# Feed-forward units of the previous image laid out over the whole image instead of six per attention head

**Profiler page.** One profiled execution on the slowest core, in us unless ns is written; L12 is line 12 of the kernel. 1 busy time (PEld: TensorE's weight loads), 2 busy tenths in 40 slices (PEclk: granted clock), 3 DMA queues, 4 the chain that ended last, 5 costly groups with the idle time before them and its releaser, 6 DMA issues.

```text
span 7197.5 us, 107815 instructions
## 1 busy us (share of the span) xinstructions
PE 6318.9 (88%) x34224; PEld 4365.3 (61%) x34224; DVE 3956.4 (55%) x8392; ACT 3349.9 (47%) x5590; POOL 1520.6 (21%) x1572
## 2 busy tenths in 40 slices
PE   4789989899898998988989898898989989889898
PEld 3456656666566665666656566565666656666566
DVE  6555465554745546465464655546555465554642
ACT  2344545445364444635445454454544545444464
POOL 1012122221222112221212212212212122221223
PEclk9778889898898988989889898898989889898898
DMA  1000000000000000000000000000000000000000
GB/s 52 5 8 6 11 7 3 11 8 11 5 3 11 8 11 5 5 9 7 11 5 11 7 3 11 5 11 7 3 11 8 11 5 3 11 8 11 5 5 5
DMA packets 24158, 62.04 MB, mean 9 GB/s; under 512 B 5074, under 2 KB 5972, under 8 KB 23508
## 3 DMA queue, kind: packets, MB, share of 16 engines
q1 hardware_dynamic: 23508, 54.02, 2.5%
HBM read 41.42 MB, written 12.58 MB: 8 GB/s over the span
## 4 chain that ended last, share of the span: by engine, by line
PE 69%; DVE 19%; issue 6%; ACT 5%; DMA 0%; POOL 0%; DVEq 0%; SPq 0%; ACTq 0%; POOLq 0%
PE h_ps L1064 11%; PE front_ps L1064 9%; DVE xs L623 9%; PE front_ps L1115 6%; PE front_ps L1290 6%; PE front_ps L1212 5%; PE front_ps L1274 5%; PE h_ps L1261 4%; PE front_ps L1303 3%; PE front_ps L1192 2%; PE front_ps L1230 2%; PE front_ps L1195 2%; DVE mx L718 2%; PE y_ps L1093 1%; PE y_ps L1089 1%
## 5 line engine op out<-in xcount | busy, mean ns | idle before, releaser
L811 POOL TENSOR_TENSOR h_lo<-h_raw,h_hi 128x512 fp32r<-128x512 f32 x768 | 1068.5, 1399 | 3952.5 <-ACT h_hi L894 3949.2
L1064 PE MATMUL h_ps<-ffn_in,w 128*128 128x512 f32 x3840 | 1083.9, 421 | 86.5 <-DVE mx L718 48.4
L1064 PEld LDWEIGHTS h_ps<-ffn_in,w 128*128 128x128 f32 x3840 | 761.2, 203 | 300.2 <-DVE mx L718 71.3
L893 ACT ACTIVATE h_raw<-h_ps,b 128x512 f32<-128x512 f32 x768 | 529.5, 690 | 662.3 <-PE y_ps L1094 483.5
L718 DVE TENSOR_REDUCE mx<-h_ps 128x1 f32<-128x512 f32 (+3 forms) x1152 | 590.1, 553 | 351.9 <-PE h_ps L1261 282.6
L904 ACT ACTIVATE probs<-front_ps 128x512 f32<-128x512 f32 (+3 forms) x1152 | 505.7, 489 | 506.9 <-PE front_ps L1277 358.5
L623 DVE SCALAR_TENSOR_TENSOR xs<-x_pad,conv_w,xs 128x1024 f32<-128x1024 f32 (+1 forms) x512 | 671.6, 1312 | 18.3
L485 DVE SCALAR_TENSOR_TENSOR y_ps<-y_ps,b,gate_rows 128x512 f32<-128x512 f32 x256 | 181.3, 754 | 664.1 <-PE y_ps L1094 664.1
L894 ACT ACTIVATE h_hi<-h_ps,b 128x512 fp32r<-128x512 f32 x768 | 526.1, 685 | 0.0
L904 ACT ACTIVATE att<-front_ps 128x512 f32<-128x512 f32 x384 | 229.6, 598 | 619.7 <-PE front_ps L1212 619.7
L1290 PE MATMUL front_ps<-probs,v_tok 128*32 128x512 f32 (+3 forms) x2304 | 493.2, 506 | 0.0
(11 more groups left out here) (224 smaller groups left out, 11717.5 us busy)
## 6 DMA issues: line engine op xcount, KB each, us to landing
x_raw<-x_dram SPq DMA_DIRECT2D x16, 512.0 KB, 4.0
x_raw<-x_dram SPq DMA_DIRECT2D x32, 256.0 KB, 4.7
x_res<-x_dram SPq DMA_DIRECT2D x16, 512.0 KB, 3.9
out_dram<-acc SPq DMA_DIRECT2D x32, 256.0 KB, 2.0
x<-group_mean_dram SPq DMA_DIRECT2D x16, 256.0 KB, 2.8
x_res<-x_dram SPq DMA_DIRECT2D x16, 256.0 KB, 4.5
out_dram<-acc SPq DMA_DIRECT2D x32, 128.0 KB, 2.3
w_raw<-w_dram SPq DMA_DIRECT2D x4, 768.0 KB, 4.8
```

Of the source, the lines that this page charges most:

```text
L811: p.tensor_tensor(h_lo[:, u % 2, :], h_raw[:, u % 2, :], h_hi[:, u % 2, :].bitcast(F32), ALU.subtract).then_inc(S["h_lo_ready"], 1)
L893: s.activation(h_raw[:, u % 2, :], up_ps(u), ACT.Gelu, bias=b1[:, col:col + 1])
L1064: last = mm(dst, l, r, start=start and i == 0, stop=stop and i == 4)
```

**Old kernel.**

- time, median of 3 runs: 7199.67 us (7197.36 to 7200.39)
- the profiled execution's own time: 7199.43 us
- its span in the trace: 7197.5 us
- TensorE matmul busy (PE): 6318.9 us, 88%
- VectorE busy (DVE): 3956.4 us, 55%
- ScalarE busy (ACT): 3349.9 us, 47%
- GpSimd busy (POOL): 1520.6 us, 21%
- mean granted TensorE clock: 0.882 of full speed
- chain that ended last: PE 69%, DVE 19%, issue 6%, ACT 5%

**Task.**

```python
x = x + conv_ssm(gn(x))        # in_proj, 3x3 depthwise conv, silu, chunked scan (8 chunks of 128 tokens),
                               # layer norm, * z, out_proj
t = t + attention(ln_t(t))     # 6 heads of 32, causal, output projection Wo
t = t + ffn(ln_t(t))           # 4 experts, top 2 by softmax gate, all computed:
#   h = gelu(x @ w1[e] + b1[e])          (192 -> 768)
#   y = h @ w2[e] + b2[e]                (768 -> 192)
#   out = sum_e gate[e] * y[e]
```

**Patch.** The units of blocks 2 to 7 are laid out anew: 12 units (12 to 23) between the chunk loop and the first head, 3 per head (24 to 41), 6 (42 to 47) around the output projection. Blocks 0 and 1 stay. The engines' queues follow: GELUs, `gate_row` and `add_outputs` go to the places that match. The maxima of head 0 use the four `front_ps` banks in place of the two `h_ps` banks. The transposes `t2t`, from which `acc` is begun, go behind the gate's matmuls, since `acc` is now in use until block 7 is added; the gate's small tiles get their own memory, and the stores of the two halves are issued apart.

```diff
@@ banks
-        add(("max", 0, k), 4 + k % 2, "dve")
+        add(("max", 0, k), k % 4, "dve")
@@ VectorE
                 split_low("split1", qkv_in)
+                if experts:
+                    add_outputs(it, 2)
...
                 maxima(0)
+                if experts:
+                    add_outputs(it, 3)
...
-                    if experts:
-                        add_outputs(it, 2 + h)
+                    if experts and h % 2 == 1:
+                        add_outputs(it, 4 + h // 2)
...
                 split_low("split3", ffn_in)
+                if experts:
+                    add_outputs(it, 7)
@@ ScalarE
+                gelus(12)
                 for c in range(CH):
                     out_of(("yt", c), y_tok[:, c, :], bank(("yt", c))[:, 0:D_INNER])
                 root(0)
+                gelus(13, 14)
...
+                    gelus(15 + n)
...
                 root(1)
+                gelus(18)
                 split_high("split1", qkv_in)
+                gelus(19)
...
-                    for u in units[:2]:
+                    for u in units[:1]:
...
                 split_high("split2", qkv_in)
-                act.wait_ge(S["out_sent"], prev(it, "out_sent", 64))
+                gelus(42, 43, 44, 45)
+                root(2)
+                gelus(46, 47)
+                if experts:
+                    gate_row(it, 7)
+                split_high("split3", ffn_in)
...
-                start_sum(0)
-                root(2)
-                start_sum(1)
-                split_high("split3", ffn_in)
                 act.wait_ge(S["gate_in"], at(it, "gate_in", 1))
                 s.activation(gt[:, 1], gt[:, 0], ACT.Exp).then_inc(S["gate_exp"], 1)
+                start_sum(0)
+                start_sum(1)
@@ TensorE
+                def piece(ups=(), downs=(), row=None):
+                    if experts:
+                        for u in ups:
+                            up(it, u)
+                        for u in downs:
+                            down(it, u)
+                        if row is not None:
+                            gate_row(it, row)
+                piece(ups=[12])
                 ... (yt)
+                piece(ups=[13, 14], downs=[12])
                 for n in range(HALVES):
                     ... (yn)
+                    piece(ups=[15 + n], downs=[13 + n])
                 ... (x1)
+                    if c == CPH - 1:
+                        piece(ups=[17], downs=[15], row=2)
+                piece(downs=[16, 17])
+                piece(ups=[18])
                 split("split1", t1n, "t1n_ready")
+                piece(ups=[19])
                 ... (queries_keys of head 0)
+                piece(ups=[20], downs=[18])
                 ... (v)
+                    if c == CPH - 1:
+                        piece(ups=[21], downs=[19])
+                piece(ups=[22], downs=[20])
                 for k in range(len(PIECES)):
+                    if k == 4:
+                        piece(ups=[23], downs=[21], row=3)
                     unshifted(0, k)
+                piece(downs=[22, 23])
                 for h in range(AH):
-                    for u in units[:2]:
-                        unit(it, u)
+                    a, b, c3 = of_head(h)
+                    piece(ups=[a])
                     ... (neg_max, nm, gathered, queries_keys)
-                    for u in units[2:]:
-                        unit(it, u)
+                    piece(ups=[b], downs=[a])
+                    piece(ups=[c3], row=4 + h // 2 if h % 2 == 1 else None)
                     ...
-                        if experts and p == 0:
-                            finish(it, 2 + h)
+                        if p == 0:
+                            piece(downs=[b, c3])
...
                 split("split2", o_tok)
+                piece(ups=[42])
                 ... (t2, with piece(ups=[43]) after its fourth chunk)
-                ... (t2t transposes)
+                piece(ups=[44], downs=[42])
+                piece(ups=[45], downs=[43])
+                piece(ups=[46], downs=[44])
+                piece(ups=[47], downs=[45], row=7)
                 split("split3", t2n, "t2n_ready")
+                piece(downs=[46, 47])
                 ... (gate)
+                ... (t2t transposes)
```

More of the change, by code:

```diff
@@ L129, in psum_plan @@
     for n in range(HALVES):
-        add(("t2t", n, 0), 2 * n, "act")
-        add(("t2t", n, 1), 2 * n + 1, "act")
-    for n in range(HALVES):
         add(("split3", n, 0), 0, "dve")
@@ L135, in psum_plan @@
     add(("gate",), 2, "dve")
+    for n in range(HALVES):
+        for b in range(2):
+            add(("t2t", n, b), (3, 0, 1, 2)[2 * n + b], "act")
     return fills
@@ L149 @@
 BLOCKS = HALVES * EXPERTS
-assert BLOCKS == 2 + AH and len(PIECES) == len(TPIECES)
+PER_HEAD = HT // 2
+FIRST_HEAD = 4 * HT
+assert FIRST_HEAD + AH * PER_HEAD == UNITS - HT and len(PIECES) == len(TPIECES)
 def hybrid_block(nc, images, ins, out):
@@ L210, in hybrid_block @@
         da_t = sb("da_t", [P, CH, NH])
-        gn_st = x1[:, 2, P:P + 24].rearrange("p (s n k) -> p s n k", s=2, n=2)
         da_rep = x1[:, 5:7, :].rearrange("p a b -> p (a b)")
@@ L217, in hybrid_block @@
         dt_tmp = x1[:, 0:2, :].rearrange("p a (b h) -> p (a b) h", h=NH).rearrange("p (k c) h -> p k c h", c=CH)
-        gt = x1[:, 2, 0:P].rearrange("p (k c e) -> p k c e", c=CH, e=EXPERTS)
-        gt4 = x1[:, 3:5, 0:P].rearrange("p k (c e) -> p k c e", c=CH)
         group_mean = x1[:, 5:8, :].rearrange("p a b -> p (a b)")[:, 0:4 * P].rearrange("p (s m) -> p s m", s=2)
-        gates_s = x1[:, 3, 0:P]
         ssm = ExitStack()
@@ L256, in hybrid_block @@
         t1n = sb("t1n", [P, CH, C_MODEL], F32, part)
+        part.close()
+        part = ExitStack()
+        gn_st = sb("gn_st", [P, 2, 2, 6], F32, part)
+        gt = sb("gt", [P, 4, CH, EXPERTS], F32, part)
+        gt4 = sb("gt4", [P, 2, CH, EXPERTS * EXPERTS], F32, part)
+        gates_s = sb("gates_s", [P, P], F32, part)
         part.close()
@@ L337, in freed, with of_head @@
             return at(it, who, RANK[b] + 1 - (PER[who] if FILLS[b][0] >= FILLS[name][0] else 0))
+        def of_head(h):
+            return range(FIRST_HEAD + h * PER_HEAD, FIRST_HEAD + (h + 1) * PER_HEAD)
         def up_ps(u):
@@ L400, in load_next, with store @@
                 load_image(it + 1)
[L402 to L409, removed]
+            def store(nx, n):
+                sp.wait_ge(S["ot_copied"], prev(nx, "ot_copied", n + 1))
+                sp.dma_start(out[bass.ds(nx - 1, 1), 0:P, half(n)].rearrange("a c t -> (a c) t"),
+                             acc[:, 0, half(n)]).then_inc(S["out_sent"], 16)
+                sp.dma_start(out[bass.ds(nx - 1, 1), P:C_MODEL, half(n)].rearrange("a c t -> (a c) t"),
+                             acc[P - REST:P, 1, half(n)]).then_inc(S["out_sent"], 16)
             def load_means(it):
-                sp.wait_ge(S["gates_ready"], at(it, "gates_ready", 1))
+                sp.wait_ge(S["drained_act"], read(it, ("t2t", HALVES - 1, 1)))
                 sp.dma_start(x1[:, 5:8, :].rearrange("p a b -> p (a b)")[:, 0:4 * P], ins["group_mean"]).then_inc(S["gm_in"], 16)
@@ L424, in _ @@
                     residual(it)
-                    stores(it)
+                    store(it, 0)
                     load_next(it)
+                    store(it, 1)
                     load_means(it)
@@ L429, in _ @@
                 residual(images - 1)
-                stores(images - 1)
-            stores(images)
+                store(images - 1, 0)
+                store(images - 1, 1)
+            store(images, 0)
+            store(images, 1)
             sp.wait_ge(S["out_sent"], 64 * (images + 1))
@@ L860, in front @@
                     pool.wait_ge(S["sbd_ready"], at(it, "sbd_ready", 1 + (c + 1) * HPG)).then_inc(passed, 1)
+                if experts:
+                    low_halves(it, range(2 * HT, 3 * HT + 1))
+                    pool.wait_ge(S["h_lo_ready"], prev(it, "h_lo_ready", 3 * HT + 1))
                 pool.wait_ge(S["filled"], full(it, ("split1", 0, 0))).then_inc(passed, 1)
@@ L867, in front @@
                 if experts:
-                    for h in range(AH):
-                        low_halves(it, range((2 + h) * HT, (3 + h) * HT))
+                    low_halves(it, range(3 * HT + 1, UNITS))
             front(0, False)
@@ L984, in front, with gelus @@
                                bank(("d", c, g)).rearrange("p (h i) -> p h i", h=HPG), ACT.Exp)
+                def gelus(*units):
+                    for u in units if experts else ():
+                        gelu(it, u)
+                gelus(12)
                 for c in range(CH):
@@ L992, in front @@
                                scale=norm_w[:, g:g + 1], bias=norm_b[:, g:g + 1])
+                    gelus(15 + n)
                 for c in range(CH):
                     out_of(("x1", c), x1[:, c, :], bank(("x1", c))[:, 0:C_MODEL])
```

(52 more changed lines are left out.)

**Estimate beforehand.** The prediction took TensorE to set the time in the heads; per image -32 (heads) + 8 (chunk loop to first head) + 5 (output projection) = -19 us, over 15 images -285 us, giving 6915 us, range 6770 to 7070 us.

**Effect.** Change in run time: -4.5%.

The kernel after takes 6870.36 us (median of 4 runs, 6867.21 to 6883.49), the kernel before in the same session 7198.51 us (7197.10 to 7200.39): 328 us less, ratio 0.9547 with a 95% interval of 0.9535 to 0.9560. The forecast was 6915 us in a range of 6770 to 7070 us.

A forecast was written before the change was run, and what follows sets the result against it.

The forecast's parts named there:

- the heads give back about 1.5 us each: Heads: 18 units out save 40.7 us per image, about 1.5 us per head is given back; about -32 us per image.
- six units around the output projection fit into the free time for +5 us: Around the output projection: six units (13.6 us) fit about 23 us free, but serial chain and late clock cost +5 us.
- twelve units between chunk loop and first head cost +8 us: Chunk loop to first head: 34.5 us of work, 27.1 us of units, 6 us added; about 68 in place of 60 us.
- four windows: Chunk loop to first head: TensorE busy 46.9 of 60 us, worth 7.7 + 10.2 + 8.2 + 8.4 = 34.5 us at full clock.
- ScalarE's queue in one lump: Chunk loop to first head: 6 us added for waits between engines and the GELUs in ScalarE's queue.
- the strongest way to a slower kernel: Both receiving stages keep their low clock: +40 - 32 = +8 us per image, 7320 us; slower by over 0.2%: chance 0.07.

**Why the prediction was right in its total and wrong in its terms.**

The main cause of the 328 us: 18 of the 48 feed-forward units per image (ten matmuls each) left the attention heads, where TensorE is full at full clock and a unit costs 2.26 us, for two stages where TensorE ran in part at half clock and waited. The heads became 40.25 us shorter per image; the six units around the output projection cost 0.03 us there, the twelve between chunk loop and first head 18.57 us. That is 21.6 us per image, 324 us over the 15 images. With the six units put back into the last head and all else kept, the kernel took 7127.8 us, 257 us more than the kernel after. So the six free units are the larger part of the gain. What is left of it without them is 71 us (7198.5 to 7127.8 us); at the heads' usual 13.6 us for six units, in place of the 16.4 us that they cost in the last head, it would be 42 us more.

Point by point:

- That the heads give back about 1.5 us each, because one `up` covers the chain from the last maximum to the negated maxima where two did, was wrong. Of the 40.7 us that 18 units cost in the heads, 40.25 us came off, where the forecast kept 9 us back (-32). From one head's first `up` to the next head's, the first five heads took 33.0 to 33.8 us and take 25.9 to 27.0 us, and the last took 28.0 and takes 21.3 us: 6.7 us less on average, and three units are 6.8 us. The wait for the negated maxima, which the 1.5 us were meant for, did not come: with one `up` in front, as with two, TensorE has no idle time ahead of their transposes in any head of the 15 images.
- That six units around the output projection fit into the free time for +5 us had the right sign of the mechanism, and the size was 0.03 us. Idle time is the smaller part: TensorE's idle went from 67.24 - 55.05 = 12.2 to 68.46 - 59.35 = 9.1 us in the images read. The larger part is the clock, from 0.64 to 0.83: the work of the stage before is worth 55.05 x 0.64 = 35.2 us at full clock, that of after 59.35 x 0.83 = 49.3 us, so 14 us of work came in for 4.3 us more of busy time. Over the 14 images the clock goes from 0.64 to 0.87, and the idle time from 11.9 to 10.2 us. That the clock follows the added work was tested: with twenty unused matmuls put there and no unit moved the kernel took 7145.4 us, 55 us less than without them, and the clock of the stage was 0.77, mean of the 14 images. The Trainium skill, in "TensorE: Matmul & The Clock Gate", section "What's actually happening", says that "the default state is throttled, and activity releases the throttle"; this run agrees with its 0.64 to 0.77. Not every activity did so here: in the kernel before TensorE works through the projection for 14 us without idle time, and the clock stays at half.
- That twelve units between chunk loop and first head cost +8 us was too low by over 10 us: +18.57. The forecast took four windows that begin 4 us into the stage and reach 6 us into the first head; on the stage itself the same sum is 33.6 (the work there, 43.67 x 0.77) + 27.1 for the units + 6 for waits = 66.7 us. The image read has 66.20 x 0.96 = 63.6 us of work, 2.6 us for the part at half clock, and 76.61 - 66.20 = 10.4 us idle. So the work came out 2.9, the clock 2.6 and the waits 4.4 us above the sum. One cause is that the forecast priced ScalarE's queue in one lump and left out that each change between GELU and square root loads a function table. With the GELU of these twelve units replaced by Identity, which needs no load there, the stage took 72.62 us, 4.0 us less for four loads, and the kernel 6833.4 us. Of the 4.0 us, 1.6 are waits and 2.4 are clock: the loads account for nearly all that the clock cost, and for 1.6 of the 4.4 us of waits. What fills the rest of the waits, and the 2.9 us of work, was not taken apart by a run.
- That the clock stays as low as it was, for 7320 us, the strongest way to a slower kernel, did not come about: 0.83 and 0.96 in the two stages.
- The total, 6915 us for 6870 us, lies as near as it does by luck, because the errors cancel: per image 8.3 us too little gained in the heads, 5 us too much charged for the output projection, 10.6 us too little for the chunk loop to first head.

How the table loads bite shows on ScalarE's timeline of the kernel after: GELU's load and two activations stand ahead of the copies of the first chunks, and a load follows the square root at once.

```profile
3535.83 1.28 ACT L912 ACT_TABLE_LOAD   x1 [3.85 <-PE h_ps L1107]
3537.13 0.69 ACT L912 ACTIVATE h_raw<-h_ps,b 128x512 f32<-128x512 f32 x1
3537.71 0.68 ACT L913 ACTIVATE h_hi<-h_ps,b 128x512 fp32r<-128x512 f32 x1
3538.28 0.87 ACT L923 ACTIVATE y_tok<-front_ps 128x384 f32<-128x384 f32 x2
...
3545.23 0.21 ACT L927 ACTIVATE ln_t<-ln_t 128x8 f32<-128x8 f32 x1 [0.42 <-DVE ln_t L535]
3545.46 1.28 ACT L912 ACT_TABLE_LOAD   x1
3546.75 0.69 ACT L912 ACTIVATE h_raw<-h_ps,b 128x512 f32<-128x512 f32 x1
```

TensorE's waits in the same stretch, with what ended them in brackets. Ahead of the second row VectorE waits for ScalarE, which loads GELU's table and runs one more unit's GELU before it copies the layer norm's first half out of PSUM; the transposes and the `up` behind this wait run at half clock:

```profile
3549.90 0.66 PE L1159 MATMUL front_ps<-ident,y_tok 128*128 128x128 f32 x4 [1.19 <-ACT xs L923]
...
3582.31 1.84 PE L1159 MATMUL front_ps<-ident,t1n 128*128 128x128 f32 x8 [2.68 <-DVE qkv_in L556]
3583.80 2.48 PE L1107 MATMUL h_ps<-ffn_in,w 128*128 128x512 f32 x5
```

In the run without the four loads the wait is 1.40 us, and the two take 1.38 and 1.39 us.

The Trainium skill, in "ScalarE: Activation LUTs", section "What ACT_TABLE_LOAD costs", puts a change of table at about 1283 ns for the load and about 1380 ns for a drain. The load agrees (1.28 us in each row). No such drain stands in these rows: the square root starts at 3545.23 us and takes 0.21 us, the load starts at 3545.46 us and the GELU at 3546.75 us, so the change took 1.3 us, and the run without the loads gave back 1.0 us for each.

**What to carry to other kernels.**

Where one engine is full at full clock in one stage and runs at half clock in another, price a piece of work by the stage it stands in: the same unit cost 2.26 us in a head, 1.55 us behind the chunk loop and nothing around the output projection. Before counting idle time, compare busy time times granted clock with the length of the stage, as that product showed the room around the output projection (35.2 of 67.24 us), and most of it was clock, not idle. The product is no promise: in the stage ahead of the first head it showed room too, and what twenty added matmuls won in clock went into waits for VectorE. Count also what the moved work does to the queues of the other engines, a change of ScalarE's table above all.

**What the runs showed of the hardware that had not been expected.**

- In the kernel before, the eight chunks of the projection follow one another without idle time for 14 us, and each runs at the lower of the two clocks (1.38 us for five matmuls), in every image. In the kernel after, one `up` stands ahead of them, and the chunks take 0.80 us in all 14 images that have it and 1.38 us in the first image, which has not. With five unused matmuls in the same place they took 0.80 us in ten of 14 images; in the other four the first four chunks still took 1.38 us, and the clock rose behind a second group.
- A raised clock need not pay. In the stage ahead of the first head twenty unused matmuls raised it from 0.77 to 0.86 in the images read, and the stage took 58.28 us (58.05 before).
- A table load can cost through TensorE's clock as well as through the wait: of the 4.0 us that four loads cost in that stage, 2.4 us were the same matmuls at a lower clock.
- The length of the stage around the output projection varies from image to image within one execution of the kernel after, from 64.6 to 69.4 us, where its other stages agree within about 2 us. The difference lies behind the gate: up to the gate's last matmul the stage takes 40.0 us in 13 of the 14 images with units, and from there to the first matmuls of the group norm 11.1 to 11.3 us at a mean clock of 0.85 in four images, 12.1 to 14.6 us at 0.52 to 0.77 in the others. Why the clock differs there was not tested.
